# An AdaLN transformer layer with NF4 weights: modulation as rows, LoRA and scales in parts, LayerNorm's first batch on ScalarE

## The chip, the cores and the metric

The kernel runs on one core of one Trainium2 chip. TensorE multiplies matrices into PSUM; VectorE, ScalarE and GpSimd do elementwise work; SyncE issues the DMAs between HBM and SBUF. Each engine runs its own list of instructions in order, and semaphores join the lists. The metric is the time of one execution on the device in microseconds.

## The reference

For eight batches of 256 tokens with 512 features: modulation, LayerNorm, an "attention" block that is linear in its input (so that its three projections and its output projection can be folded into one matrix), a gated MLP with NF4 weights and LoRA, and then a second LayerNorm and a gated MLP with fp16 weights.

```python
mod = (_silu(L0_c) @ L0_wmod).reshape(L0_c.shape[0], 6, 1, -1)
sa, ca, ga, sb, cb, gb = (mod[:, 0], mod[:, 1], mod[:, 2], mod[:, 3], mod[:, 4], mod[:, 5])
...
h = _layernorm(x, axis=-1) * (1 + ca) + sa
x = x + ga * _L0_attn_ref(h, ...)
h = _layernorm(x, axis=-1) * (1 + cb) + sb
x = x + gb * _L0_ffn_ref(h, L0_ffn_W_gate, L0_ffn_W_up, L0_ffn_W_down)
# in _L0_attn_ref, with every W = NF4[codes] * scales and _lin_lora(x, W, A, B) = x W' + (x A') B'
attn = (q + k + v) / 3.0
x1 = x + _lin_lora(attn, W_o, A[3], B_o)
h = jax.nn.silu(g) * u          # g, u: LoRA projections of x1 to 1792
return x1 + _lin_lora(h, W_down, A_down, B_down)
```

## The kernel before

All of it is one program, written out by hand: every engine has a block of calls (`@block.sync`, `@block.gpsimd`, `@block.scalar`, `@block.vector`, `@block.tensor`), and the order of the calls in a block is the order on that engine. The waits are semaphores that count. DMAs are all issued by SyncE into one queue and share 16 DMA engines.

The first 100 us are the stage that the change touches. It does these things side by side.

**Decoding the attention weights.** The codes come in four units u = 0 to 3 (128 of the 512 middle features each; 2048 columns of int32). A polynomial in three factors takes the place of the table of 16 values: VectorE clips the codes for factor f (`clip_a(u, f)`, L741), ScalarE squares them (seven squares for a unit, `square_a(u, i)` with i = 0 to 6, L539), VectorE multiplies the factors together (`product_a(u, f)`, L759/L766 for f = 0, which also brings in the scales, then L727, and L772 in unit 3). Factor 0 needs a unit's first three squares, factor 1 six, factor 2 all seven.

**LoRA.** The LoRA matrices arrive as one tile of 128 x 1472 (`lora_raw`). VectorE splits it into a high and a low fp16 part (L906, L908), SyncE writes both to HBM (`lora_dram`, four writes, semaphore `lora_out`), and reads them back in another arrangement: six pieces for attention (`put_attn`), twelve for the MLP (`put_mlp`). The tiles `lora_raw`, `lora_hi` and `lora_lo` lie where the LayerNorm output `hT` of the first batches is written later, so that output must wait for the writes.

**Folding.** `prep_attn(u)` on TensorE adds LoRA products (L1136, L1139) and, by fp32 identity matmuls, the three decoded projections and the output projection (L1148, L1151); its halves are `prep_lora(u)` and `prep_sums(u)`. ScalarE and VectorE turn the sums into high and low fp16 parts (`attn_high`, `attn_low`), and `fold(u)` multiplies them into the folded matrix (L1123 to L1125).

**Modulation.** silu of the condition times six weight tiles of 1 MB (`wmod` 0 to 5, here in the order sa, ca, sb, cb, ga, gb). The first two are done as columns (`mod_columns(n)`, L1108: the weights are the stationary operand, 8 columns move), which gives `modT` with the features on the partitions. The other four are done as rows (`mod_wide(n, bank)`, L1117: the condition is stationary, 40 wide, and 512 weight columns move), in pairs. `mod_second` (L882) and `mod_gates` (L887) on VectorE copy these.

**LayerNorm.** Two batches form a chunk: VectorE's statistics (`ln_first(c)`, L845 to L863), GpSimd's power and normalisation in place (L448, L455), TensorE's transposes (`ln_transpose(b)`, L1184), then modulation from PSUM (`ln_modulate`: on VectorE L869 for batches 0, 5 and 7, on ScalarE L576 for the others), ScalarE's high half (`ln_high`, L584) and GpSimd's low half (`ln_low`, L461).

The order that matters: VectorE goes `product_a(1, 2)`, `clip_a(2, 2)`, `attn_low(0)`, `mod_second`, `ln_modulate(0, 0)`, `product_a(2, 0)`, a clip, `product_a(2, 1)`, two clips, `attn_low(1)`, `mod_gates`, `ln_first(1)`, `product_a(2, 2)`. TensorE goes `prep_attn(0)`, `mod_wide(2)` and `(3)`, `ln_transpose(0)`, `prep_attn(1)`, `mod_wide(4)` and `(5)`, `ln_transpose(1)`, `fold(0)`, `prep_lora(2)`, `prep_sums(2)`, and later, from 79 us, the X1 matmuls with the folded matrix and then the MLP.

## Time and profile before

| | us |
|---|---|
| median of 3 runs | 867.29 (866.84 to 867.83) |
| profiled execution | 866.57 |
| its span | 864.7 |
| TensorE busy in the span | 842.8 |
| VectorE, ScalarE, GpSimd busy | 464.5, 384.4, 236.2 |

The span is the part of the execution that the profiler records; 1.9 us lie around it. The timeline gives each instruction, or run of like instructions, with its start and length in us and, in brackets, how long the engine was idle before it and what ended that. A line number is that of the helper that issues the instruction, so that `prep_sums` of every unit shows as L1148. An fp32 matmul shows as two instructions. The ends of matmuls include the pipeline's, so rows of one engine overlap a little.

### The profile page before, as it was taken

To read this page: it belongs to the slowest core of one execution; us is meant where nothing else is said; L and a number is where in the kernel's file an instruction comes from. 1 tells how busy PE (TensorE), PEld (TensorE's weight loads), DVE (VectorE), ACT (ScalarE), POOL (GpSimd) and SP (SyncE) were. 2 spreads that over 40 slices of the span, in tenths; PEclk is the share of its full clock that TensorE was granted. 3 is DMA by queue.
4 is the path that set the end of the run, shared out by engine and by line. 5 is a ranking of instruction groups with operands and counts; after the bars stand their busy time and mean duration, and the time that the engine had idled before them with its cause. 6 is when DMAs were issued, how large, how long until landed. Compare 5 with 4: busy or idle time off the path is not lost.

```text
span 864.7 us, 12103 instructions
## 1 busy us (share of the span) xinstructions
PE 842.8 (97%) x3938; PEld 392.5 (45%) x3938; DVE 464.5 (54%) x580; ACT 384.4 (44%) x459; POOL 236.2 (27%) x175
## 2 busy tenths in 40 slices
PE   4899999999999999999999999999999999999998
PEld 4434544444444444444444444444444444444443
DVE  5999857877777565577777168862121222122112
ACT  8897955777777000477777201123203303311320
POOL 2364813222222000222222224433303302311320
PEclk9999999999999999999999999999999999999999
DMA  8894022244433622122220526760120001002001
GB/s 305 336 233 122 1 74 72 69 105 103 98 93 86 159 98 84 38 74 73 74 72 11 209 57 140 150 152 0 30 85 8 1 36 36 0 12 61 0 0 49
DMA packets 57164, 73.54 MB, mean 85 GB/s; under 512 B 38160, under 2 KB 40080, under 8 KB 55600
## 3 DMA queue, kind: packets, MB, share of 16 engines
q1 hardware_dynamic: 57136, 73.18, 30.0%
q8 instruction: 16, 0.26, 0.1%
q14 instruction: 12, 0.10, 0.0%
HBM read 59.81 MB, written 4.96 MB: 75 GB/s over the span
## 4 chain that ended last, share of the span: by engine, by line
PE 92%; DMA 2%; ACT 2%; DVE 2%; SPq 1%; issue 1%; POOL 0%; POOLq 0%; DVEq 0%; ACTq 0%
PE bank L1329 22%; PE bank L1124 18%; PE bank L1125 18%; PE bank L1123 18%; PE lora_bank L1345 10%; PE bank L1117 2%; PE lora_bank L1148 1%; DMA lora_split<-hidden_region 1%; PE lora_bank L1193 1%; ACT scratch_region L576 1%; ACT dequant_region L539 1%; DMA weights_region<-gates 1%; DMA z_region<-in_codes_a 0%; PE bank L1184 0%; PE lora_bank L1151 0%
## 5 line engine op out<-in xcount | busy, mean ns | idle before, releaser
L466 POOL TENSOR_TENSOR hidden_region<-scratch_region,hidden_region 128x512 f32 x112 | 147.1, 1314 | 501.9 <-ACT hidden_region L595 501.9
L987 DVE SCALAR_TENSOR_TENSOR scratch_region<-bank,scratch_region 128x512 f32<-128x512 f32 x112 | 77.3, 691 | 234.8 <-PE bank L1329 146.1
L1329 PE MATMUL bank<-x_region,dequant_region 128*128 (+1 forms) x896 | 194.0, 379 | 0.0
L539 ACT ACTIVATE dequant_region<-dequant_region 128x1536 f32<-128x1536 f32 (+1 forms) x117 | 175.7, 1542 | 3.5 <-DVE dequant_region L741 1.4
L1123 PE MATMUL bank<-x_region,weights_region 128*128 128x512 f16 x448 | 169.8, 379 | 0.0
L1124 PE MATMUL bank<-x_region,weights_region 128*128 128x512 f16 x448 | 169.8, 379 | 0.0
L1125 PE MATMUL bank<-x_region,weights_region 128*128 128x512 f16 x448 | 169.8, 379 | 0.0
L595 ACT ACTIVATE hidden_region<-scratch_region 128x512 f32 (+1 forms) x112 | 70.4, 629 | 195.8 <-DVE scratch_region L987 195.8
L1329 PEld LDWEIGHTS bank<-x_region,dequant_region 128*128 x896 | 87.6, 98 | 105.8 <-issue 0.3
L1345 PE MATMUL lora_bank<-down_weights_region,hidden_region 128*128 128x512 f16 x448 | 97.5, 379 | 0.9 <-DVE weights_region L1079 0.9
L1123 PE MATMUL bank<-down_weights_region,hidden_region 128*128 128x512 f16 x224 | 84.9, 379 | 0.0
L1124 PE MATMUL bank<-down_weights_region,hidden_region 128*128 128x512 f16 x224 | 84.9, 379 | 0.0
L1125 PE MATMUL bank<-down_weights_region,hidden_region 128*128 128x512 f16 x224 | 84.9, 379 | 0.0
L727 DVE SCALAR_TENSOR_TENSOR dequant_region<-dequant_region 128x1536 f32<-128x1536 f32 x42 | 79.4, 1889 | 6.8 <-ACT dequant_region L539 6.7
L710 ACT ACTIVATE scratch_region<-bank 128x512 f32<-128x512 f32 x56 | 33.4, 596 | 90.1 <-PE bank L1329 90.1
L1345 PEld LDWEIGHTS lora_bank<-down_weights_region,hidden_region 128*128 128x128 f16 x448 | 43.8, 98 | 53.9 <-DVE weights_region L1079 1.3
L1124 PEld LDWEIGHTS bank<-x_region,weights_region 128*128 128x128 f16 x448 | 43.8, 98 | 52.9
L1125 PEld LDWEIGHTS bank<-x_region,weights_region 128*128 128x128 f16 x448 | 43.8, 98 | 52.8
L1123 PEld LDWEIGHTS bank<-x_region,weights_region 128*128 128x128 f16 x448 | 43.8, 98 | 51.3
L590 ACT ACTIVATE scratch_region<-bank 128x512 f32<-128x512 f32 x56 | 32.8, 586 | 75.9 <-issue 69.3
L1079 DVE SCALAR_TENSOR_TENSOR weights_region<-lora_bank,weights_region 128x512 f32<-128x512 f32 x16 | 11.1, 691 | 76.7 <-PE lora_bank L1345 65.3
L448 POOL TENSOR_TENSOR constants_region<-constants_region 128x2 f32<-128x2 f32 (+1 forms) x12 | 17.6, 1468 | 68.4 <-DVE constants_region L839 35.7
(136 smaller groups left out, 769.3 us busy)
## 6 DMA issues: line engine op xcount, KB each, us to landing
dequant_region<-in_scales_m SPq DMA_DIRECT2D x28, 384.0 KB, 5.3
z_region<-in_codes_m SPq DMA_DIRECT2D x9, 768.0 KB, 6.6
z_region<-in_x SPq DMA_DIRECT2D x8, 512.0 KB, 4.4
weights_region<-in_x SPq DMA_DIRECT2D x16, 256.0 KB, 2.6
dequant_region<-gates SPq DMA_DIRECT2D x16, 256.0 KB, 6.5
weights_region<-gates SPq DMA_DIRECT2D x16, 256.0 KB, 3.9
out<-weights_region SPq DMA_DIRECT2D x16, 256.0 KB, 2.0
down_weights_region<-in_codes_m SPq DMA_DIRECT2D x5, 768.0 KB, 6.3
```

The source lines that it names most:

```text
L466: pool.tensor_tensor(dst[:, 1], hidden_row[:, s], dst[:, 0], ALU.subtract).then_inc(hid_lo, 1)
L539: act.activation(dst, dst, ACT.Square, bias=bias, scale=scale).then_inc(sq_ready, 1)
L590: return act.activation(hidden_row[:, s], gate_bank[s], ACT.Silu, scale=1.0 / WS)
L595: act.activation(dst[:, 0], hidden_row[:, s], ACT.Copy).then_inc(hid_hi, 1)
L710: act.activation(hidden_row[:, s], gate_bank[s], ACT.Silu).then_inc(silu_done, 1)
L727: return dve.scalar_tensor_tensor(dst, sq, OFFSET[f], dst, ALU.add, ALU.mult)
L987: dve.scalar_tensor_tensor(hidden_row[:, s], up_bank[s], scale, hidden_row[:, s], ALU.mult, ALU.mult)\
L1123: pe.matmul(dst, lhs[0], rhs[0], start=first, stop=False)
L1124: pe.matmul(dst, lhs[0], rhs[1], start=False, stop=False)
L1125: return pe.matmul(dst, lhs[1], rhs[0], start=False, stop=end)
L1329: last = pe.matmul(bk.rearrange("p (t n) -> p t n", t=4), F_gu[:, 2 * i + s, g, k * P:(k + 1) * P], h2T[:, bass.ds(4 * tg, 4), a, k], star ...
L1345: last = pe.matmul(out_bank[j % 2], hid2[:, m, a, j * P:(j + 1) * P], F_d[:, m], start=(m == 0 and a == 0), stop=(m == MT - 1 and a == 1))
```

## The change

The change has five parts.

1. The first two modulation tiles are done as rows too: `mod_wide(0)` and `(1)` in the place of the columns, and `mod_wide(2)` moves ahead of the wait for the LoRA pieces. ScalarE copies the rows out of PSUM (`mod_rows1`) ahead of the first square of unit 1, TensorE transposes them (`mod_turn`, four transposes of 40 rows), and VectorE takes `modT` from there.
2. The LoRA tile comes in two loads, the first 512 columns (attention) and the other 960. Each is split and written to HBM apart: two writes early, four after the loads of x. The first load of the rest is behind `wmod` 2 and the codes of unit 2. The scales of the output projection come in three loads instead of two.
3. `wmod` 2 is loaded ahead of the LoRA pieces.
4. `ln_modulate(0, 0)` goes from VectorE to ScalarE, to the place of `ln_high(0, 0)` behind square 4 of unit 2, with its waits for the LoRA writes (now six, count 96) and for `modT`.
5. GpSimd waits for the last product of unit 3 before `ln_low(1, 1)`.

Cut to its core (declarations of semaphores and unchanged lines are left out):

```diff
@@ -150,6 +150,7 @@
         modB = view(DQ, MT * 2 * H * 2, f32, 2 * 2 * H).rearrange("p (s c n) -> p s c n", s=2, c=2)
+        mod_rows1 = view(HID, 55296, f32, H)
         mod_rows2 = view(HID, 53248, f32, H)
...
@@ -218,7 +220,7 @@
-        LC, AT_TILES = 704, P * 704
+        LA, LC, AT_TILES = 512, 704, P * 704
         lora_row = [lora_dram[a, 0:AT_TILES].rearrange("(r q c) -> r q c", r=R, q=8) for a in range(2)]
@@ -266,27 +268,28 @@
                                  scales_o[h:h + 1, first * H:last * H].partition_broadcast(64)
-                                 .rearrange("p a n -> p (a n)")).then_inc(sco_in[int(first > 0)], 16)
+                                 .rearrange("p a n -> p (a n)")).then_inc(sco_in[first], 16)
             sp.dma_start(sc_q.rearrange("p t s -> p (t s)"), scales_qkv).then_inc(scq_in, 16)
-            sp.dma_start(lora_raw, lora).then_inc(lora_in, 16)
+            sp.dma_start(lora_raw[:, 0:LA], lora[:, 0:LA]).then_inc(lora_in, 16)
             load_scales_o(0, 1)
             load_codes_a(1)
-            load_scales_o(1, 4)
+            load_scales_o(1, 2)
             for a, src in ((0, lora_hi), (1, lora_lo)):
-                sp.dma_start(lora_dram[a, 0:AT_TILES].rearrange("(p c) -> p c", c=LC), src[:, 0:LC])\
+                sp.dma_start(lora_dram[a, 0:AT_TILES].rearrange("(p c) -> p c", c=LC)[:, 0:LA], src[:, 0:LA])\
                     .then_inc(lora_out, 16)
-                sp.dma_start(lora_dram[a, AT_TILES:AT_TILES + R * MT * 384].rearrange("(p n) -> p n", n=768),
-                             src[0:112, LC:LW]).then_inc(lora_out, 16)
+            load_wmod(2)
             load_codes_a(2)
-            sp.wait_ge(lora_out, 64)
+            sp.dma_start(lora_raw[:, LA:LW], lora[:, LA:LW]).then_inc(lora_more, 16)
+            sp.wait_ge(lora_out, 32)
             sp.wait_ge(lora_clear, 3)
@@ -294,13 +297,20 @@
             load_x(1)
-            for n in range(2, 4):
-                load_wmod(n)
+            load_wmod(3)
             load_codes_a(3)
                 load_wmod(n)
+            load_scales_o(2, 4)
             load_x(2)
             load_x(3)
+            sp.wait_ge(lora_split, 4)
+            for a, src in ((0, lora_hi), (1, lora_lo)):
+                sp.dma_start(lora_dram[a, 0:AT_TILES].rearrange("(p c) -> p c", c=LC)[:, LA:LC], src[:, LA:LC])\
+                    .then_inc(lora_out, 16)
+                sp.dma_start(lora_dram[a, AT_TILES:AT_TILES + R * MT * 384].rearrange("(p n) -> p n", n=768),
+                             src[0:112, LC:LW]).then_inc(lora_out, 16)
+            sp.wait_ge(lora_out, 96)
             for g, (a, b) in enumerate(((0, 0), (1, 0), (0, 1))):
@@ -476,6 +486,8 @@
             ln_normalise(1, 1)
+            pool.wait_ge(sq_used, NF * 4)
             ln_low(1, 1, hT)
@@ -603,9 +615,14 @@
                 for i in range(NS):
+                    if (u, i) == (1, 0):
+                        act.wait_ge(mod_done, 2)
+                        act.activation(mod_rows1[0:40], mod_bank[0][0:40, :], ACT.Copy).then_inc(rows1_ready, 1)
                     square_a(u, i)
                     if i == 4 and u == 2:
-                        ln_high(0, 0)
+                        act.wait_ge(lora_out, 96)
+                        act.wait_ge(modT_ready, 2)
+                        ln_modulate(0, 0)
                     if i == (5 if u == 3 else 6):
@@ -759,7 +776,7 @@
                                          sc_q[:, u].unsqueeze(2).broadcast_to([P, 24, BLOCK]), ALU.add, ALU.mult)
-                if u < 2:
+                if u < 3:
                     dve.wait_ge(sco_in[u], 32)
@@ -870,12 +887,12 @@
-            def mod_columns(g):
-                dve.wait_ge(mod_done, 2 * g + 2)
-                src = mod_bank[g][:, 0:8 * NB].rearrange("p (h c b) -> p h c b", h=2, b=NB)
-                dst = modT[:, :, 8 * g:8 * g + 8].rearrange("p b (h c) -> p h c b", h=2)
-                dve.tensor_copy(dst[:, 0], src[:, 0]).then_inc(modT_ready, 1)
-                dve.tensor_scalar(dst[:, 1], src[:, 1], 1.0, None, ALU.add).then_inc(modT_ready, 1)
+            def mod_columns():
+                dve.wait_ge(mod_turned, 1)
+                src = bank[2][:, 0:4 * 40].rearrange("p (c b) -> p c b", b=40)
+                dst = modT[:, :, 0:8].rearrange("p b (h c) -> p h c b", h=2)
+                dve.tensor_copy(dst[:, 0], src[:, :, 0:NB]).then_inc(modT_ready, 1)
+                dve.tensor_scalar(dst[:, 1], src[:, :, 32:32 + NB], 1.0, None, ALU.add).then_inc(modT_ready, 1)
@@ -902,29 +919,32 @@
                 clip_a(0, f)
+            def split_lora(part, done):
+                dve.tensor_scalar(lora_hi[:, part], lora_raw[:, part], LS, None, ALU.mult).then_inc(lora_split, 1)
+                dve.wait_ge(lora_split, done + 1)
+                dve.scalar_tensor_tensor(lora_lo[:, part], lora_raw[:, part], LS, lora_hi[:, part],
+                                         ALU.mult, ALU.subtract).then_inc(lora_split, 1)
             dve.wait_ge(lora_in, 16)
-            dve.tensor_scalar(lora_hi, lora_raw, LS, None, ALU.mult).then_inc(lora_split, 1)
-            dve.wait_ge(lora_split, 1)
-            dve.scalar_tensor_tensor(lora_lo, lora_raw, LS, lora_hi, ALU.mult, ALU.subtract).then_inc(lora_split, 1)
+            split_lora(slice(0, LA), 0)
             product_a(0, 0)
             clip_a(1, 2)
+            dve.wait_ge(lora_more, 16)
+            split_lora(slice(LA, LW), 2)
             product_a(1, 0)
             clip_a(2, 1)
-            mod_columns(0)
+            mod_columns()
             product_a(1, 2)
             mod_second()
-            dve.wait_ge(lora_out, 64)
-            dve.wait_ge(modT_ready, 2)
-            ln_modulate(0, 0)
             product_a(2, 0)
@@ -1099,15 +1119,13 @@
-            def mod_columns(n):
-                pe.wait_ge(wmod_in[n], 16)
+            def mod_turn():
+                pe.wait_ge(rows1_ready, 1)
                 for c in range(KT):
-                    for k in range(KT):
-                        at = (4 * (n % 2) + c) * NB
-                        last = pe.matmul(mod_bank[n // 2][:, at:at + NB], wm[n][:, k, c * P:(c + 1) * P], csT[:, k],
-                                         start=(k == 0), stop=(k == 3))
-                last.then_inc(mod_done, 1)
+                    last = pe.transpose(bank[2][:, 40 * c:40 * c + 40], mod_rows1[0:40, c * P:(c + 1) * P],
+                                        identF[0:40, 0:40])
+                last.then_inc(mod_turned, 1)
@@ -1197,11 +1215,12 @@
             pe.wait_ge(cs_ready, 2)
-            mod_columns(0)
-            mod_columns(1)
+            mod_wide(0, mod_bank[0])
+            mod_wide(1, mod_bank[0])
+            mod_wide(2, mod_bank[1])
+            mod_turn()
             pe.wait_ge(put_attn, 96)
             prep_attn(0)
-            mod_wide(2, mod_bank[1])
             mod_wide(3, mod_bank[1])
```

TensorE from the second modulation tile on, before. `x_region` and `hidden_region` hold the modulation weights, `lora_bank` the sums of `prep_attn`:

```order
L1108 MATMUL bank<-constants_region,x_region 128x8 [waits wmod_in1]
L1108 MATMUL bank<-constants_region,x_region 128x8 x15
L1136 MATMUL lora_bank<-weights_region 128x512 [waits put_attn]
L1136 MATMUL lora_bank<-weights_region 128x512 x2
L1139 MATMUL lora_bank<-weights_region 128x512
L1148 MATMUL lora_bank<-x_region,constants_region 128x512 [waits qkv_acc]
L1148 MATMUL lora_bank<-x_region,constants_region 128x512 x2
L1151 MATMUL lora_bank<-x_region,constants_region 128x512 [waits sq_used]
L1117 MATMUL bank<-hidden_region,constants_region 40x512 [waits wmod_in2]
L1117 MATMUL bank<-hidden_region,constants_region 40x512 x3
L1117 MATMUL bank<-hidden_region,constants_region 40x512 [waits wmod_in3]
L1117 MATMUL bank<-hidden_region,constants_region 40x512 x3
```

And now, from the third tile on (the first two are `mod_wide` calls like it):

```order
L1135 MATMUL bank<-hidden_region,constants_region 40x512 [waits wmod_in2]
L1135 MATMUL bank<-hidden_region,constants_region 40x512 x3
L1126 MATMUL bank<-constants_region,hidden_region 128x40 [waits rows1_ready]
L1126 MATMUL bank<-constants_region,hidden_region 128x40 x3
L1154 MATMUL lora_bank<-weights_region 128x512 [waits put_attn]
L1154 MATMUL lora_bank<-weights_region 128x512 x2
L1157 MATMUL lora_bank<-weights_region 128x512
L1166 MATMUL lora_bank<-x_region,constants_region 128x512 [waits qkv_acc]
L1166 MATMUL lora_bank<-x_region,constants_region 128x512 x2
L1169 MATMUL lora_bank<-x_region,constants_region 128x512 [waits sq_used]
L1135 MATMUL bank<-hidden_region,constants_region 40x512 [waits wmod_in3]
L1135 MATMUL bank<-hidden_region,constants_region 40x512 x3
```

The column matmuls are gone, the `mod_wide` of tile 2 and the transposes (L1126) stand ahead of the wait on `put_attn`, and one `mod_wide` is left behind `prep_attn(0)`.

ScalarE in unit 2 (squares, then the high half of LayerNorm's first batch), before:

```order
L539 ACTIVATE down_weights_region<-down_weights_region 128x2048 [waits sq_ready]
L539 ACTIVATE dequant_region<-dequant_region 128x2048 [waits clip_done]
L584 ACTIVATE hidden_region<-scratch_region 128x4x2x128 [waits ln_mod]
L539 ACTIVATE down_weights_region<-down_weights_region 128x2048 [waits sq_ready]
L539 ACTIVATE dequant_region<-dequant_region 128x2048 [waits sq_ready]
L561 ACTIVATE hidden_region<-lora_bank 128x512 [waits attn_prep]
```

And now:

```order
L551 ACTIVATE down_weights_region<-down_weights_region 128x2048 [waits sq_ready]
L551 ACTIVATE dequant_region<-dequant_region 128x2048 [waits clip_done]
L588 ACTIVATE scratch_region<-lora_bank,constants_region 128x256 [waits ln_T,modT_ready,lora_out]
L588 ACTIVATE scratch_region<-lora_bank,constants_region 128x256
L588 ACTIVATE scratch_region<-bank,constants_region 128x256 x2
L596 ACTIVATE hidden_region<-scratch_region 128x4x2x128 [waits ln_mod]
L551 ACTIVATE down_weights_region<-down_weights_region 128x2048 [waits sq_ready]
L551 ACTIVATE dequant_region<-dequant_region 128x2048 [waits sq_ready]
L573 ACTIVATE hidden_region<-lora_bank 128x512 [waits attn_prep]
```

Four activations stand ahead of the copy to `hidden_region`, and the first of them waits for `ln_T`, `modT_ready` and `lora_out`, ahead of squares 5 and 6 of the unit.

SyncE's issues behind the second codes load, before:

```order
L267 DMA down_weights_region<-in_scales_o 64x1536 x2
L284 DMA lora_split<-hidden_region 128x704 [waits lora_split]
L286 DMA lora_split<-hidden_region 112x768
L284 DMA lora_split<-hidden_region 128x704
L286 DMA lora_split<-hidden_region 112x768
L240 DMA z_region<-in_codes_a 128x2048 [waits clip_done]
L263 DMA weights_region<-lora_split 16x8x256 [waits lora_clear,lora_out]
L263 DMA weights_region<-lora_split 16x8x256 x5
L234 DMA z_region<-in_x 128x2x512 x2
L260 DMA hidden_region<-in_wmod 128x2048 x2
L240 DMA z_region<-in_codes_a 128x2048 [waits clip_done]
L260 DMA dequant_region<-in_wmod 128x2048
```

And now:

```order
L287 DMA lora_split<-hidden_region 128x512 [waits lora_split]
L287 DMA lora_split<-hidden_region 128x512
L262 DMA hidden_region<-in_wmod 128x2048
L242 DMA z_region<-in_codes_a 128x2048 [waits clip_done]
L291 DMA hidden_region<-in_lora 128x960
L265 DMA weights_region<-lora_split 16x8x256 [waits lora_clear,lora_out]
L265 DMA weights_region<-lora_split 16x8x256 x5
L236 DMA z_region<-in_x 128x2x512 x2
L262 DMA hidden_region<-in_wmod 128x2048
L242 DMA z_region<-in_codes_a 128x2048 [waits clip_done]
L262 DMA dequant_region<-in_wmod 128x2048
L262 DMA hidden_region<-in_wmod 128x2048
```

The 128x2048 load of `wmod` 2, the codes and the rest of the LoRA tile are issued ahead of the six pieces (`weights_region<-lora_split`); the other LoRA writes have moved behind the last of the x loads.

## Rows read from the trace of the kernel before

**Rows 1.** The page, part 1: busy us, share of the span and instructions.

```profile
PE 842.8 (97%) x3938; PEld 392.5 (45%) x3938; DVE 464.5 (54%) x580; ACT 384.4 (44%) x459; POOL 236.2 (27%) x175
```

**Rows 2.** Waits of TensorE, whole span: us in total, times, longest us.

```profile
PE lora_bank L1136 <- DMA weights_region<-lora_split: 2.5, 1, 2.5
...
PE lora_bank L1148 <- DVE x_region L727: 1.0, 1, 1.0
```

**Rows 3.** Timeline, TensorE, 12 to 62 us: start, us, engine, line, count, idle before.

```profile
12.91 13.79 PE L1108 MATMUL bank<-constants_region,x_region 128*128 128x8 f32 x64 [12.91 <-DMA x_region<-in_wmod]
...
29.23 1.46 PE L1136 MATMUL lora_bank<-weights_region 128*128 128x512 f16 x3 [2.53 <-DMA weights_region<-lora_split]
...
30.91 4.76 PE L1148 MATMUL lora_bank<-x_region,constants_region 128*128 128x512 f32 x6
...
36.47 7.06 PE L1117 MATMUL bank<-hidden_region,constants_region 128*40 128x512 f32 x16
...
43.46 0.66 PE L1184 MATMUL lora_bank<-constants_region,z_region 128*128 128x128 f32 x4
...
45.25 2.74 PE L1148 MATMUL lora_bank<-x_region,constants_region 128*128 128x512 f32 x6
...
52.24 3.60 PE L1117 MATMUL bank<-hidden_region,constants_region 128*40 128x512 f32 x8
...
61.34 2.84 PE L1148 MATMUL lora_bank<-x_region,constants_region 128*128 128x512 f32 x6 [1.03 <-DVE x_region L727]
```

**Rows 4.** Timeline, VectorE, 34 to 62 us.

```profile
34.46 0.16 DVE L863 TENSOR_SCALAR constants_region<-constants_region 128x4 f32<-128x4 f32 x1
...
43.57 0.74 DVE L882 TENSOR_SCALAR hidden_region<-bank,constants_region 40x512 f32<-40x512 f32 x1 [0.81 <-PE bank L1117]
...
49.91 2.29 DVE L727 SCALAR_TENSOR_TENSOR x_region<-down_weights_region,x_region 128x2048 f32<-128x2048 f32 x1
...
54.99 0.68 DVE L826 TENSOR_TENSOR hidden_region<-lora_bank,hidden_region 128x512 f16<-128x512 f32 x1
...
55.88 0.68 DVE L887 COPY hidden_region<-bank 40x512 f32<-40x512 f32 x1 [0.21 <-PE bank L1117]
...
59.54 2.35 DVE L727 SCALAR_TENSOR_TENSOR x_region<-dequant_region,x_region 128x1536 f32<-128x1536 f32 x2
```

**Rows 5.** Timeline, ScalarE, 19 to 84 us.

```profile
19.77 1.89 ACT L539 ACTIVATE down_weights_region<-down_weights_region 128x2048 f32<-128x2048 f32 x1
...
23.07 1.91 ACT L539 ACTIVATE dequant_region<-dequant_region 128x2048 f32<-128x2048 f32 x1 [1.40 <-DVE dequant_region L741]
...
26.69 7.29 ACT L539 ACTIVATE dequant_region<-dequant_region 128x2048 f32<-128x2048 f32 x4
...
46.63 1.06 ACT L584 ACTIVATE hidden_region<-scratch_region 128x1024 f16<-128x1024 f32 x1 [0.46 <-DVE scratch_region L869]
...
82.00 1.91 ACT L576 ACTIVATE scratch_region<-lora_bank,constants_region 128x256 f32<-128x256 f32 x4
```

**Rows 6.** By line (ns min/median/max): L455; timeline: L461; L772 from 72.3 to 73.5.

```profile
L455 POOL TENSOR_SCALAR z_region<-z_region,constants_region x16: 760/766/3936, 38.1 to 105.8; 128x512 f32<-128x512 f32 x16
...
70.56 2.41 POOL L461 TENSOR_TENSOR hidden_region<-scratch_region,hidden_region 128x1024 f16<-128x1024 f32 x1 [3.59 <-ACT hidden_region L584]
...
L772 DVE SCALAR_TENSOR_TENSOR x_region<-down_weights_region,x_region x1: 2608/2608/2608, 70.9 to 70.9; 128x512 f32<-128x512 f32 x1
```

**Rows 7.** Stretches (last: clock, DMA share, GB/s); chain; landing of the issue at 31.5.

```profile
0.00:24.00 24.00, 11.09 (x53) 11.12 (x53) 15.23 (x14) 19.06 (x16) 5.70 (x11) 1.00 0.89 318
24.00:29.00 5.00, 2.70 (x13) 2.61 (x13) 4.63 (x5) 5.00 (x4) 0.00 (x0) 1.00 0.45 122
29.00:45.00 16.00, 15.77 (x39) 5.84 (x40) 13.67 (x23) 14.00 (x10) 9.47 (x5) 1.00 0.99 395
...
26.68 2.51 DMA weights_region<-lora_split
...
z_region<-in_x SPq DMA_DIRECT2D x1, 512.0 KB, 22.2
```

7 lines of the change are left out of this document (4 added, 3 removed).

## The prediction

> **What bounds the kernel now.** I read the page's busy times first: TensorE works 842.8 of 864.7 us [rows 1], so a gain has to take work off TensorE, let it start sooner, or close a wait. Its waits come next: behind the 12.91 us for the first modulation weights [rows 3] the longest are 2.5 us for the rearranged LoRA rows and 1.0 us before `prep_sums(2)` [rows 2]. Everything that the change touches lies before 100 us, so I followed TensorE's instructions there [rows 3], then what VectorE, ScalarE and GpSimd do beside it [rows 4 to 6], and the transfers [rows 7]. TensorE has no gap between 29.23 and 61.3, which makes it look like the bound. But at 61.34 it was VectorE's product of unit 2 that ended last, and that product stands behind a fixed row on VectorE: the copy of the gate rows at 55.88, LayerNorm's second chunk, then the product at 59.54 [rows 4]. I call this **the meeting point**: the copy starts when TensorE has done `mod_wide(5)` (it waited 0.21 us for that) and VectorE has done `attn_low(1)` (54.99 + 0.68 = 55.67). From the copy's start to TensorE's 61.34 are 5.46 us. Behind 61.34 TensorE waits for nothing of 1 us any more [rows 2], and only one wait of GpSimd is changed there. So the shift of the meeting point is the shift of the end.
>
> **Part 1, the modulation as rows.** Before, the 64 instructions of the column matmuls take 13.79 us from 12.91, 0.215 us each [rows 3]. They go. Two `mod_wide` calls of 8 instructions each take their place; such an instruction takes 7.06/16 = 0.44 us in the row at 36.47, twice that at the low clock. Which clock? In the row at 29.23 three 512-column matmuls take 1.46 us, 0.43 us each and the last one's end (512 columns in 0.43 us is 1.2 GHz), and the rise to 2.4 GHz shows within the row at 30.91: six instructions in 4.76 us against 2.74 us at 45.25, 2.0 us more. With 1.9 us of LoRA matmuls before it, the low level lasted about 5 us from the restart. The column matmuls had run for 13.8 us before it without a rise, so a level that never rises in this stretch is the bound on the slow side. The LoRA load is 0.49 MB shorter, at 318 GB/s [rows 7] up to 1.5 us, so the first weights land near 11.6 instead of 12.9. Five us at 0.85 us (6 instructions), then 10 at 0.44: done at 21.0 (bounds: 18.6 if it rises at once, 25.3 if never). `mod_wide(2)` and four transposes follow, in time in which TensorE would wait anyway. So 3.5 us of TensorE work leave the stretch behind the LoRA wait.
>
> **Part 2, the copy of the rows on ScalarE.** It stands ahead of the first square of unit 1 and waits for both `mod_wide` calls; behind it are queued all squares of unit 1. Before, that square began at 19.77 [rows 5]. Now the copy ends at 21.7 (no row shows it on ScalarE; VectorE's copy of as many gate values took 0.68 us [rows 4]). Seven squares at 7.29/4 = 1.82 us end at 34.4, against 33.98 before, since a wait of 1.4 us for the clip at 23.07 disappears (the codes land sooner) [rows 5]. Two copies from PSUM (0.55 us each) and five squares of unit 2 (9.1 us) bring ScalarE to its new LayerNorm step at **44.6**.
>
> **Part 3, LoRA and scales in parts.** The first write back to HBM is 0.26 MB rather than 0.71, but the six LoRA pieces now queue behind 2.6 MB (`wmod` 2, codes of unit 2, the rest of the LoRA rows) where they had 1.05 MB ahead. In the old order the queue ran at 0.45 of its share from 24 to 29 us [rows 7]; that slack is filled. The wait for the pieces ends near 28 instead of 29.23: 8.3 MB are issued up to and with them, 318 GB/s for 24 us are 7.63 MB, the other 0.67 take 1.7 us, and a piece lands 2.5 us after its issue into an empty queue [rows 7]; to within 1.5 us. Whatever it gives, TensorE then runs `prep_attn(0)` and `mod_wide(3)` and stops at `ln_transpose(0)`, which needs GpSimd's first two normalised tiles. Those come at 38.10 + 3.94 + 0.77 = 42.8 (the first tile took 3936 ns, the others mostly 766 [rows 6]); LayerNorm's statistics before them stay at 34.5 [rows 4], because VectorE now splits the rest of LoRA (1.7 us) just where it had waited. TensorE therefore waits some 6 us and gains only 43.46 - 42.8 = 0.6 us. From there to the end of `mod_wide(5)` are 12.4 us [rows 3]: **55.3**. After a wait the clock may be low again. Bounds: nothing, or 5 us at half speed, 2.5 us. The nearest row is the restart at 29.23, behind a 2.5 us wait, which began low; I take 2.5: **57.8**.
> The Trainium skill, "TensorE: Matmul & The Clock Gate", What's actually happening, says that the array's clock goes back to 1.2 GHz after an idle stretch. By that rule the 57.8 stands; without it 55.3. No row before shows a fall from the high level.
>
> **Part 4, LayerNorm's first batch on ScalarE.** VectorE loses four instructions (1.9 us) and the wait of 0.81 us before 43.57 [rows 4], and reaches unit 2's first product near 43.4, 3 us sooner. But the next product, at 49.91, needs the sixth square of unit 2, and ahead of that square ScalarE now has: a wait for the transposes (43.9 to 44.8), a wait for **all six LoRA writes**, four activations (1.91 us) and the copy (1.06) [rows 5]. The four late writes are issued behind both x loads. Bytes through them are 15.55 MB (codes 4.2, `wmod` 6.3, x 2.1, scales 1.1, LoRA 1.85); by 24 us 318 GB/s times 24 = 7.63 are moved, the rest at the 395 GB/s of 29 to 45 ends at 24 + 20.1 = 44.1; and landing takes the same 2.5 us [rows 7]. So **46.6**, with bounds 44.6 (no latency beyond the bytes) and 53.7 (where the last x load landed before, issued at 31.5 plus 22.2, behind small LoRA rows). From there: 2.9 (LayerNorm), 1.8 (square), and VectorE's 55.67 - 49.91 = 5.8 to the end of `attn_low(1)`. To it comes GpSimd's low half: it starts as soon as the high half is there, with VectorE idle, takes up to 2.4 us, and the square is ready after 1.8. At 70.9 a 512-column product took 2608 ns instead of 678 beside such a GpSimd step [rows 6]. I take 0.5 us. Sum: 46.6 + 2.9 + 1.8 + 0.5 + 5.8 = **57.6**.
> The Trainium skill, "SBUF — State Buffer", Who interferes with whom, says that of VectorE and GpSimd the one that starts second is held until the first is done. The row at 70.9 agrees.
>
> **Part 5, GpSimd's new wait** keeps `ln_low(1)` (and behind it `ln_low(2)` and the power step of chunk 2) until VectorE's last product, near 71.6. It takes away the 1.9 us above; TensorE, however, is busy with six identity matmuls until 73.5, so it gains 0.1 us. `ln_low(1)` is needed only by the first X1 matmul at 79.2. The MLP's LoRA pieces, now issued from 47 instead of 33, are needed near 99.
>
> **The sum.** The meeting point moves from 55.88 to the later of 57.8 and 57.6, so +1.9, less 0.1: +1.8 us. The profiled execution took 866.57 (span 864.7 and 1.9 around it) and would take 868.4; the median of the runs is 0.7 above it, 867.29, so **869.1**. A measurement here can tell about 0.2%, 1.7 us.
>
> **Rivals.**
> (a) *No net change*: the late writes land by 45 and the clock stays high. Then TensorE is done at 55.3 and VectorE at 44.8 + 11.0 = 55.8, the meeting point stays: 867.2, 866.7 to 868.3. For it: the transfers have no idle stretch left, and my 2.5 us of latency may be too much. Against: both must hold; either alone leaves 57.6 to 57.8. It decides at a landing of the writes at 45 us.
> (b) *The writes or the first rows are late*: landing at 50 gives 50 + 11.0 = 61.0, +5.1, 872.4; rows never at the high level put ScalarE 4.3 us later, 871.4. For it: the last x load took 22.2 us with small rows in flight [rows 7]. Against: in the new order the small rows come behind it.
> (c) *Faster*: the clock rises at once in the first `mod_wide`, ScalarE never waits for it, everything lands in time, GpSimd costs nothing. ScalarE's step starts at 43.4 at the soonest, plus 10.5 is 53.9; TensorE must also be under its 55.3, which needs the 3.94 us normalise (other tiles 0.77) to find VectorE off SBUF. With 53.9 the end moves -2.0, 865.3.
> (d) *It does not do what it says*: the removed VectorE step was no part of the bound, since GpSimd's tiles and TensorE hold the meeting point. That is the upper part of (a).
>
> **How the numbers follow.** Forecast, 868.3 to 870.5 around 869.1: 0.50, of which a little over half lies beyond 0.2%. (a) with (d) 0.25, all within 0.2%. (b) 0.19, slower. (c) 0.06. So slower 0.28 + 0.19 = 0.47, same 0.22 + 0.25 = 0.47, faster 0.06. The range leaves out the fast part of (c) with a sliver of (a), and half of (b): 866.8 to 872.2.
>
> **What would show it.** Right: TensorE waits about 6 us before `ln_transpose(0)` for GpSimd and has 0.85 us identity matmuls behind it; ScalarE waits near 45 to 47 for a transfer into `lora_split`; VectorE idles from 47 to 51. Wrong: no such wait of ScalarE (part 4 falls, (a)); 512-column matmuls at 0.22 us at 44 (part 3's 2.5 us falls); normalised tiles well before 42 (c); the copy of rows far from 21.7 (part 1).

## The result, and the profile after the change

| | kernel before | changed kernel |
|---|---|---|
| median of 10 runs each | 866.79 us | 870.56 us |
| lowest to highest | 866.0 to 867.83 | 868.82 to 871.93 |
| ratio, 95% interval | | 1.0042 [1.0033, 1.005] |
| profiled execution: its time, its span | 866.57, 864.7 | 868.82, 867.0 |

The changed kernel is slower by 0.42%. The median is 1.5 us above the 869.1 predicted, inside the range of 866.8 to 872.2; as a change it is +3.8 us on the medians of these runs where +1.8 was forecast. The profiled execution is its fastest one. It shows +2.3 us of span where the medians differ by +3.8, so it holds only a part of the explanation; the rest is the matter of the second group of experiments.

The page, part 1, beside [rows 1]. TensorE has 4.7 us less work and yet ends later:

```profile
PE 838.1 (97%) x3894; PEld 381.6 (44%) x3894; DVE 460.4 (53%) x578; ACT 386.9 (45%) x464; POOL 233.8 (27%) x175
```

TensorE's waits from 34 to 76 us (in total, times, longest). Before there was only the second of these, with 1.0 us [rows 2]:

```profile
PE lora_bank L1202 <- POOL z_region L465: 4.3, 1, 4.3
PE lora_bank L1166 <- DVE x_region L744: 3.0, 1, 3.0
PE bank L1141 <- DVE hidden_region L904: 0.2, 1, 0.2
```

TensorE's timeline, the answer to [rows 3] (start, us, engine, line, count, idle before):

```profile
11.71 8.51 PE L1135 MATMUL bank<-x_region,constants_region 128*40 128x512 f32 x16 [11.71 <-DMA x_region<-in_wmod]
...
28.89 1.46 PE L1154 MATMUL lora_bank<-weights_region 128*128 128x512 f16 x3 [3.96 <-DMA weights_region<-lora_split]
...
42.65 1.11 PE L1202 MATMUL lora_bank<-constants_region,z_region 128*128 128x128 f32 x4 [4.33 <-POOL z_region L465]
...
52.77 3.60 PE L1135 MATMUL bank<-hidden_region,constants_region 128*40 128x512 f32 x8
...
64.27 2.84 PE L1166 MATMUL lora_bank<-x_region,constants_region 128*128 128x512 f32 x6 [3.04 <-DVE x_region L744]
```

Both row products are done at 20.2, the LoRA pieces are there at 28.9 and the transposes start at 42.65, 0.8 us sooner than before. But `prep_sums(2)` starts at 64.27 against 61.34, +2.93. ScalarE and VectorE, the answers to [rows 5] and [rows 4], show why:

```profile
43.22 1.90 ACT L551 ACTIVATE dequant_region<-dequant_region 128x2048 f32<-128x2048 f32 x1
48.04 1.02 ACT L588 ACTIVATE scratch_region<-lora_bank,constants_region 128x256 f32<-128x256 f32 x2 [2.92 <-DMA lora_split<-hidden_region]
48.95 1.02 ACT L588 ACTIVATE scratch_region<-bank,constants_region 128x256 f32<-128x256 f32 x2
50.00 1.06 ACT L596 ACTIVATE hidden_region<-scratch_region 128x1024 f16<-128x1024 f32 x1
50.97 1.89 ACT L551 ACTIVATE down_weights_region<-down_weights_region 128x2048 f32<-128x2048 f32 x1
```

```profile
52.89 2.53 DVE L744 SCALAR_TENSOR_TENSOR x_region<-down_weights_region,x_region 128x2048 f32<-128x2048 f32 x1 [6.26 <-ACT down_weights_region L551]
...
58.81 0.67 DVE L904 COPY hidden_region<-bank 40x512 f32<-40x512 f32 x1
...
62.46 2.35 DVE L744 SCALAR_TENSOR_TENSOR x_region<-dequant_region,x_region 128x1536 f32<-128x1536 f32 x2
```

ScalarE reaches its new LayerNorm step at 45.1 and stands there for 2.92 us, until the late LoRA writes have landed at 48.0. LayerNorm (2.93 us) and the sixth square follow, VectorE idles 6.26 us for that square, and the meeting point (the gate-row copy) moves from 55.88 to 58.81. The chain of the window 20 to 75 us (start, us, what; pieces under 0.1 us are left out) passes through the writes:

```profile
28.90 3.29 SPq L309
32.24 2.13 SPq L311
34.42 2.13 SPq L309
36.59 11.42 DMA lora_split<-hidden_region
48.04 1.94 ACT scratch_region L588 x4
```

The four write instructions take SP 3.3, 2.1, 2.1 and 1.8 us. In the kernel before, ahead of the bulk of the loads, the four writes took 0.3 to 0.4 us each (the last of them, of the same size as the two at L311, from SP's timeline of before):

```profile
13.81 0.43 SPq L286 DMA_DIRECT2D lora_split<-hidden_region  x1
```

The slow issue alone does not explain the late landing: from 29 to 38.4 us, while these four are issued, the DMA engines move 421 GB/s. The stretches of the changed kernel, with DMA share and GB/s as the last two numbers, show where the bytes lost time:

```profile
24.00:28.00 4.00, 0.92 (x6) 0.32 (x4) 3.06 (x5) 4.00 (x4) 0.00 (x0) 1.00 1.20 129
...
36.00:40.00 4.00, 2.32 (x6) 0.47 (x4) 4.00 (x6) 3.39 (x3) 3.90 (x2) 1.00 1.00 419
40.00:44.00 4.00, 1.35 (x7) 1.35 (x8) 4.00 (x6) 4.00 (x3) 4.00 (x3) 0.75 1.02 234
```

The DMA engines are busy throughout (share 1.00 to 1.20), but from 24 to 28 us, while the six small LoRA pieces are on their way (they land by 28.89), they move 129 GB/s, and from 40 to 44 only 234. Over 24 to 47 us they move 326 GB/s on the average. The bytes thin out from 47.2 us, and ScalarE's wait ends at 48.04.

Of the 2.93 us, 2.3 are left in the span. TensorE's LoRA tiles begin 2.75 us later (133.73 against 130.98), and a wait of TensorE for the gate rows at 630 to 633 us, which was 0.85 us long before and is 0.40 now, gives back another 0.45 (the kernel before, then the changed one):

```profile
630.82 12.26 PE L1345 MATMUL lora_bank<-down_weights_region,hidden_region 128*128 128x512 f16 x56 [0.85 <-DVE weights_region L1079]
```

```profile
633.12 12.26 PE L1364 MATMUL lora_bank<-down_weights_region,hidden_region 128*128 128x512 f16 x56 [0.40 <-DVE weights_region L1099]
```

### The profile page after: what moved, and what is told of

It reads as the page before. It is cut to its first block, busy times and chain, and to the rows that moved or that the text cites. A ratio compares the mean times of both kernels' runs of the same rounds, so it can differ in the third digit from the quotient of the medians.

```text
span 867.0 us, 12025 instructions
## 1 busy us (share of the span) xinstructions
PE 838.1 (97%) x3894; PEld 381.6 (44%) x3894; DVE 460.4 (53%) x578; ACT 386.9 (45%) x464; POOL 233.8 (27%) x175
## 4 chain that ended last, share of the span: by engine, by line
PE 88%; DMA 3%; ACT 3%; DVE 2%; SPq 2%; issue 1%; POOL 0%; POOLq 0%; DVEq 0%; ACTq 0%
PE bank L1348 22%; PE bank L1142 18%; PE bank L1143 18%; PE bank L1141 18%; PE lora_bank L1364 10%; DMA z_region<-in_codes_a 1%; DMA lora_split<-hidden_region 1%; ACT scratch_region L588 1%; DVE x_region L744 1%; PE lora_bank L1211 1%; SPq L309 1%; PE lora_bank L1166 1%; ACT dequant_region L551 1%; DMA weights_region<-gates 0%; PE bank L1202 0%
```

## The experiments

Theory A ("W" in the texts written ahead of the runs): the late landing of the LoRA writes sets the meeting point, whichever engine waits for it. Rivals: the place of LayerNorm's step on ScalarE, the GpSimd interference, the new wait of GpSimd. All runs were timed in five rounds beside the kernel before; medians of before beside them lie between 866.6 and 867.1.

| kernel | median us (n) | ratio to before, 95% | span |
|---|---|---|---|
| changed kernel again | 869.1 (5) | 1.0036 [1.0023, 1.005] | 867.2 |
| norm back on VectorE | 868.91 (10) | 1.0032 [1.0022, 1.0041] | 867.1 |
| high half later | 866.56 (11) | 1.0006 [0.9995, 1.0017] | 864.6 |
| writes early | 866.5 (11) | 0.9998 [0.9989, 1.0007] | 864.6 |
| before + GpSimd wait | 866.42 (11) | 0.9997 [0.9988, 1.0006] | 864.8 |
| 0.5 MB ahead of the writes | 871.45 (5) | 1.0056 [1.0042, 1.0069] | 869.5 |
| filled wait | 869.35 (8) | 1.0028 [1.0017, 1.0038] | 867.3 |
| 0.5 MB ahead, filled wait | 870.97 (6) | 1.0041 [1.0029, 1.0054] | 870.2 |
| writes early, `mod_wide(4)` earlier | 868.21 (12) | 1.0011 [1.0002, 1.0019] | 866.1 |
| before + rows alone | 866.04 (11) | 0.999 [0.9981, 0.9999] | 863.8 |
| before + earlier product | 865.39 (11) | 0.9988 [0.9979, 0.9997] | 863.4 |
| writes early, `mod_wide(4)` and product earlier | 864.18 (7) | 0.9972 [0.9961, 0.9984] | 862.4 |

**Changed kernel again.** No edit.

> The changed kernel itself, once more, as the base of the next run on the same chip. Theory W: the six LoRA writes land near 48 and ScalarE waits for them again; 869 to 871. Its runs spread over 3 us where those of before spread over 1.8, which W puts down to the landing time, since that is now on the path without slack.

The landing (ScalarE's step at 48.03), the meeting point (58.80) and `prep_sums(2)` (64.26) come back to within 0.02 us. Other starts do not: the transposes begin at 42.09 instead of 42.65. One of the five runs took 871.14, the others 868.8 to 869.5, so that the median is 2.5 us above the kernel before, not 3.8. The expectation put the spread down to the landing time; the two profiled landings are alike.

**LayerNorm's first batch back on VectorE**, everything else as changed (the first piece is ScalarE's, the second VectorE's):

```diff
-                        act.wait_ge(lora_out, 96)
-                        act.wait_ge(modT_ready, 2)
-                        ln_modulate(0, 0)
+                        ln_high(0, 0)
...
             mod_second()
+            dve.wait_ge(lora_out, 96)
+            dve.wait_ge(modT_ready, 2)
+            ln_modulate(0, 0)
```

> The changed kernel with LayerNorm's first batch modulated on VectorE again, at its old place, with the wait for all six writes; everything else as changed. Theory W (the late landing is the cost, whichever engine waits for it): VectorE stands from 43 to 48, then the modulation (1.9 us) and 9.2 us to the end of attn_low(1), near 59: 870 to 871 us. Rival M (the move to ScalarE, which is full of squares, is the cost): 867, as before.

VectorE now stands where ScalarE stood, to the same moment (VectorE's timeline):

```profile
47.94 0.99 DVE L884 TENSOR_SCALAR scratch_region<-lora_bank,constants_region 128x256 f32<-128x256 f32 x2 [5.35 <-DMA lora_split<-hidden_region]
...
58.83 0.67 DVE L902 COPY hidden_region<-bank 40x512 f32<-40x512 f32 x1
```

The meeting point is the same within 0.02 us. While the landing is late, the move to ScalarE, the change's most visible part, is worth nothing either way. The expectation of 870 to 871 was at least 1.1 us too high for the median; 4 of the 10 runs lie at 870.2 to 871.3.

**The wait for the writes, and what needs it, behind square 6** on ScalarE. LayerNorm's four activations stay where they are; they write to scratch, and only the copy (`ln_high`, which `False` leaves out of the call) into the LoRA rows' place needs the writes.

```diff
-                        act.wait_ge(lora_out, 96)
                         act.wait_ge(modT_ready, 2)
-                        ln_modulate(0, 0)
+                        ln_modulate(0, 0, False)
+                    if i == 6 and u == 2:
+                        act.wait_ge(lora_out, 96)
+                        ln_high(0, 0)
```

> The changed kernel, but ScalarE no longer waits for the six LoRA writes ahead of square 5 of unit 2: the four activations of LayerNorm's first batch stay where they are, and the wait and the copy into the area that the writes read from come behind square 6. Theory W (the wait for the late writes holds the squares, the squares hold VectorE's product): the sixth square is ready near 49 instead of 52.8, VectorE reaches the end of attn_low(1) near 55, and the meeting point goes to TensorE's end of mod_wide(5), 56.1, against 55.9 in the kernel before: 867.0 us, within 0.5 of before. Rival T (TensorE's 4.3 us wait for GpSimd's tiles and the low clock after it are the cost): nothing moves, 869 to 871.

ScalarE's stall is gone, and in the profiled execution and the median so is the loss; 3 of the 11 runs still lie at 868.7 to 870.1. ScalarE's timeline:

```profile
44.67 1.00 ACT L588 ACTIVATE scratch_region<-lora_bank,constants_region 128x256 f32<-128x256 f32 x2
...
50.07 1.05 ACT L597 ACTIVATE hidden_region<-scratch_region 128x1024 f16<-128x1024 f32 x1
```

**The writes ahead of the fifth modulation weight** in SP's queue (the whole loop of four writes is moved), ScalarE as changed:

```diff
             load_codes_a(3)
+            sp.wait_ge(lora_split, 4)
+            for a, src in ((0, lora_hi), (1, lora_lo)):
...
             for n in range(4, 6):
                 load_wmod(n)
...
             load_x(3)
-            sp.wait_ge(lora_split, 4)
-            for a, src in ((0, lora_hi), (1, lora_lo)):
...
```

> The changed kernel with the four late LoRA writes issued ahead of modulation tiles 4 and 5, the scales and the last x loads. Theory W: they land near 37 to 39, ScalarE goes from square 4 (done near 45) straight into LayerNorm's batch, the sixth square is ready near 50, VectorE is through attn_low(1) near 56: 867.0 us, within 0.6 of before. Rival T: 869 to 871, since TensorE waits for the same tiles.

Again no stall of ScalarE, and no loss in the median (4 of the 11 runs lie at 867.3 to 868.1). In both kernels the meeting point is 0.4 to 0.5 us later than before (56.32, 56.42), and TensorE's end of `mod_wide(5)` sets it (idle of 0.91 and 0.29 us before the copy), while the span is 0.1 us shorter than before: the wait at 630 us gives that half microsecond back.

**The kernel before with the wait of GpSimd alone:**

```diff
             ln_normalise(1, 1)
+            pool.wait_ge(sq_used, NF * 4)
             ln_low(1, 1, hT)
```

> The kernel before with only the change's wait of GpSimd ahead of its low half of batch 1. Theory W and my sum: VectorE's last product of unit 3 takes 0.7 us instead of 2.6, but TensorE is busy until then, so 0.1 us are gained: 866.7, within 0.1% of before. Rival G (that stall was on the path): 865.0.

No effect on the end, within 0.1%. It does what it is for (VectorE's four products take 2.48 us here and in the changed kernel instead of 4.41), but TensorE has work then.

**0.5 MB more ahead of the late writes**, a plain copy from HBM to HBM:

```diff
+            sp.dma_start(spare, wmod[0, :, 0:1024]).then_inc(spare_in, 16)
             sp.wait_ge(lora_split, 4)
             for a, src in ((0, lora_hi), (1, lora_lo)):
```

> The changed kernel with one more transfer of 0.5 MB, from HBM to HBM, issued ahead of the four late LoRA writes; nobody reads it. Theory W: the landing moves from 48.0 by what 0.5 MB take at the queue's rate (1.3 us at 395 GB/s, up to 2.6 where reading and writing HBM both count), and ScalarE's step, VectorE's product, the meeting point and the end move by the same: 1.3 to 2.6 us over the changed kernel. Rival T (TensorE's wait for GpSimd): no move.

Landing and meeting point move by the same 0.66 us (48.69, 59.46), as theory A wants, though by half of the 1.3 us that I gave as the least. The time rose by 2.35 us, the span by 2.3, which is inside my 1.3 to 2.6 by luck. The remaining 1.65 us stand right behind the meeting point. TensorE's timeline, and its stretches 64 to 72 (third number from the end: granted clock):

```profile
64.91 4.20 PE L1169 MATMUL lora_bank<-x_region,constants_region 128*128 128x512 f32 x6 [3.04 <-DVE x_region L747]
```

```profile
64.00:68.00 4.00, 3.09 (x5) 1.35 (x6) 3.73 (x4) 3.16 (x3) 3.90 (x2) 0.78 1.06 247
68.00:72.00 4.00, 4.00 (x13) 1.65 (x12) 1.72 (x3) 2.25 (x4) 2.54 (x4) 0.79 0.62 137
```

The six identity matmuls take 4.20 us where the changed kernel's take 2.84: behind the 3.04 us wait TensorE's clock had gone to its lower level. In the changed kernel's two profiled executions the clock stayed at 1.00 behind the same wait. That gave **theory B**: the 3 us wait that the late meeting point opens before `prep_sums(2)` lowers the clock in some executions and not in others, and this is the difference between the profiled +2.3 and the medians' +3.8. The kernel with 0.5 MB has one run of five at 869.72 (mean clock 0.996 where the others have 0.993 and 0.994), which is the changed kernel's 869.1 and the 0.66.

**The wait filled**, in the changed kernel: the four LoRA matmuls of unit 2 run four times (the first three results are overwritten; the second argument closes their accumulation):

```diff
-            prep_attn(2)
+            for _ in range(4):
+                prep_lora(2, _ < 3)
+            prep_sums(2)
             fold(1)
```

> The changed kernel, with the four LoRA matmuls of unit 2 run four times instead of once ahead of prep_sums(2) (the first three times their result is overwritten), so that TensorE works through about 2.6 of the 3.0 us that it waits there; nothing that another engine needs comes sooner or later. Theory (TensorE's clock falls behind this wait in some executions and not in others, and that splits the changed kernel's runs into 868.8 to 869.8 and 870.4 to 871.9): prep_sums(2) still begins at 64.3, the granted clock is 1.0 from 64 to 72, all runs lie at 868.6 to 869.8 with a median near 869.0. Rival (the spread has another origin, the transfers for one): as many runs above 870.4 as before, median 869.1 to 870.5. Second rival (more TensorE work slows VectorE or costs clock elsewhere): above 870.5.

Seven of eight runs lie at 868.5 to 869.7, one at 870.75. The changed kernel had 7 of its 15 above 870.4. This points the way theory B says and against the rival, but with eight runs it is no proof (if both had the same share, so large a difference would come up about one time in eight), and no unfilled changed kernel ran beside it. And the profile shows what was not filled: another wait of 1.7 us before `fold(0)`'s last column, which also hangs on the gate rows.

**The same fill with the 0.5 MB ahead.** (Edit: both of the above.)

> The kernel with 0.5 MB more ahead of the late writes, with the same fill of the wait before prep_sums(2). Without the fill it took 871.45, of which I put 0.66 us down to the later landing and 1.65 us to the clock, 0.78 of full speed from 64 to 72 us. Theory: with the fill the granted clock there is 1.0 and only the 0.66 us are left above the changed kernel: 869.8, span 867.9, prep_sums(2) at 64.9. Rival (the 1.65 us are contention from the additional transfer, or come from elsewhere): 871.0 to 871.6, clock under 0.9 again or six identity matmuls still at 4.2 us.

Missed: 870.97, and a span of 870.2 in the profiled execution, which is the slowest of its six. This time the writes landed at 50.20, not at 48.69, the meeting point was 60.98, and the clock fell one wait earlier, before the fold, ahead of the fill:

```profile
61.70 0.61 PE L1144 MATMUL bank<-hidden_region 128*128 128x512 f16 x1 [3.52 <-DVE hidden_region L907]
...
67.37 2.74 PE L1169 MATMUL lora_bank<-x_region,constants_region 128*128 128x512 f32 x6
```

```profile
60.00:64.00 4.00, 2.29 (x6) 0.88 (x7) 4.00 (x7) 4.00 (x3) 0.00 (x0) 0.68 0.98 313
```

The fill, begun at the lower level, was no longer done when VectorE's product was ready, and cost time itself. So the run does not decide what it was made for. It does show that a landing behind so many queued bytes varies by 1.5 us between two kernels whose instructions are alike up to it (why is open), and that the clock falls behind whichever wait has become long, not only before `prep_sums(2)`.

**The writes early and `mod_wide(4)` ahead of the first transposes**, so that TensorE works while GpSimd normalises (the writes are moved as above; TensorE's part of the edit):

```diff
             mod_wide(3, mod_bank[1])
+            mod_wide(4, row_bank)
             ln_transpose(0, xin[:, 0])
             prep_attn(1)
             pe.wait_ge(modT_ready, 2)
-            mod_wide(4, row_bank)
             mod_wide(5, row_bank)
```

> The changed kernel with the late writes ahead of the fifth modulation weight, and mod_wide(4) ahead of the first transposes on TensorE, where it waits for GpSimd; the product of unit 2 stays where it is. Theory (with the writes early VectorE sets the meeting point, near 56.2, and TensorE has time to spare there, so the 1.1 us that the best kernel gains over the early writes plus the moved product need both moves together): 866.2 to 866.6, the same as the early writes alone (866.5), TensorE at the end of mod_wide(5) near 54.5. Rival (TensorE's work in the wait is worth something by itself, through a clock that stays high or through the folds behind the meeting point): 865.0 to 865.8.

Here I expected 866.2 to 866.6 and got 868.21. The meeting point is where it was before (55.89; expected 56.2). But TensorE, done earlier, now waits 3.04 us before `prep_sums(2)`, where the kernel with the early writes alone waits 1.02, and the profiled execution shows the lower clock behind it:

```profile
61.34 4.54 PE L1166 MATMUL lora_bank<-x_region,constants_region 128*128 128x512 f32 x6 [3.04 <-DVE x_region L744]
```

```profile
60.00:64.00 4.00, 2.66 (x4) 1.16 (x5) 4.00 (x4) 3.58 (x3) 3.90 (x2) 0.79 1.02 231
64.00:68.00 4.00, 4.00 (x12) 1.65 (x11) 1.45 (x3) 1.82 (x3) 2.96 (x4) 0.79 0.31 74
```

`prep_sums(2)` starts at 61.34, to the digit where it starts before, and its six matmuls take 1.70 us longer (4.54 against 2.84). The fastest of the twelve runs is 866.16, where I put the kernel; nine are over 1.3 us above it. Nothing that this stretch waits for was late here; the clock was low. This is the clearest case for theory B.

The mean granted clock that is on record for every timed execution supports the first half of theory B, that the slower executions are those with less clock:

| kernel | lower times (clock) | higher times (clock) |
|---|---|---|
| before, all runs | all (0.999 to 1.000) | none |
| changed, 15 runs | 8 at 868.8 to 869.8 (0.994 to 0.996) | 7 at 870.4 to 871.9 (0.992 to 0.994) |
| writes early, `mod_wide(4)` earlier | 2 at 866.2 to 866.9 (0.998) | 10 at 867.3 to 869.4 (0.993 to 0.995) |
| high half later | 8 at 866.3 to 867.0 (0.995 to 0.996) | 3 at 868.7 to 870.1 (0.992 to 0.994) |
| writes early | 7 at 865.7 to 866.7 (0.996) | 4 at 867.3 to 868.1 (0.994) |

0.002 of 868 us are 1.7 us of full clock. Only the groups of one kernel can be compared so: the granted clock does not count the low level ahead of the first rise (in the kernel before it reads 1.00 from 29 to 45 us [rows 7], where six identity matmuls take 4.76 us instead of 2.74 [rows 3]). The kernel before spreads over 865.8 to 868.6 us with its clock at 0.999 to 1.000, so the clock is not the only source of spread. And a mean over the span does not say where the clock was low. The last two kernels have the higher group as well, and their wait before `prep_sums(2)` is only 1.0 us; there TensorE, behind its 3.8 us wait for GpSimd, sets the meeting point. So the place of the loss in the changed kernel's slower executions is not shown.

**The kernel before with part 1 alone** (both first products as rows, their copy on ScalarE, four transposes; `mod_wide(2)` stays behind `prep_attn(0)`, and the excerpt shows TensorE's part):

```diff
             pe.wait_ge(cs_ready, 2)
-            mod_columns(0)
-            mod_columns(1)
+            mod_wide(0, mod_bank[0])
+            mod_wide(1, mod_bank[0])
+            mod_turn()
```

> The kernel before with part 1 of the change alone: the first two modulation products as rows, copied on ScalarE ahead of the first square of unit 1, turned by four transposes; loads, writes and LayerNorm as before. Theory (this part only shortens TensorE's work inside a wait, and the meeting point is set by VectorE): both products end near 21.4, TensorE waits some 6 to 7 us for the LoRA rows at 29.2, the meeting point stays at 55.9 within 0.3: 866.6, 866.2 to 867.3. Rival 1 (the copy holds back ScalarE's squares of unit 1, about 0.5 to 1 us by 34): 867.2 to 867.7. Rival 2 (the longer wait costs clock behind 29.2, and TensorE becomes the later one at the meeting point): 867.5 to 869.

Faster by 0.1% of the time, 1.0 us on the medians and 0.9 on the spans, just below my 866.2 to 867.3. The theory was wrong in one point: it is TensorE that ends last at the meeting point here, as in the kernel before (VectorE waits 0.21 us for it in both), so work saved on TensorE moves it. TensorE waits 6.6 us for the LoRA rows, and starts on them at 29.42; the lower clock level ends sooner behind them (first row; 4.76 us before [rows 3]), and the gate-row copy (55.26) comes 0.62 us sooner, `prep_sums(2)` 0.61:

```profile
31.10 3.96 PE L1151 MATMUL lora_bank<-x_region,constants_region 128*128 128x512 f32 x6
...
60.73 2.84 PE L1151 MATMUL lora_bank<-x_region,constants_region 128*128 128x512 f32 x6 [1.03 <-DVE x_region L732]
```

**The kernel before with unit 2's third product ahead of LayerNorm's second statistics** on VectorE:

```diff
-            ln_first(1)
             product_a(2, 2)
+            ln_first(1)
```

> The kernel before with only the product of unit 2, factor 2, ahead of LayerNorm's second chunk. Theory W with the meeting point: the 1.0 us that TensorE waits for that product at 61.3 goes, TensorE's own work binds behind it: 865.7 us, 1.0 below before. Rival: the normalised tiles of the second chunk then come too late for the transposes at 74.5 and nothing is gained: 866.7.

`prep_sums(2)` starts at 59.96 without a wait, 1.38 us sooner, and the time falls by 1.2. The 3.1 us of LayerNorm statistics between the meeting point and the product that TensorE waits for were in the way.

**All three moves in the changed kernel:** the writes early, `mod_wide(4)` ahead of the transposes, that product earlier.

> The changed kernel with three edits: the late writes ahead of modulation tile 4, mod_wide(4) ahead of the first transposes (in TensorE's wait for GpSimd), and VectorE's product of unit 2, factor 2, ahead of LayerNorm's second chunk instead of behind it. Theory W with the meeting point: TensorE is through mod_wide(5) near 52.3, VectorE through attn_low(1) near 55.4, the product's first part near 57.8 instead of 61.2, and from there ScalarE's squares of unit 3 bind: the last product of unit 3 ends near 71 instead of 73.5. 864.4 us, 2.3 below before. Rival P (the first 100 us are bound by TensorE's own work): 866.5, no gain.

864.18 us, the fastest kernel here: 2.4 us under the kernel before beside it, and 5 to 6 under the changed one. `prep_sums(2)` starts at 58.54; TensorE's longest wait from 34 to 76 us is 1.6 us, and the clock is 1.00 from 36 us on:

```profile
56.88 0.39 PE L1141 MATMUL bank<-hidden_region 128*128 128x512 f16 x1 [1.63 <-DVE hidden_region L904]
...
58.54 2.84 PE L1166 MATMUL lora_bank<-x_region,constants_region 128*128 128x512 f32 x6
```

**TensorE's waits and its clock**, from all the profiled executions with a wait of 1.6 us or more there. The clock behind a wait is the granted clock of the four-microsecond stretches that hold the work behind it.

| wait of TensorE | where | clock behind it |
|---|---|---|
| 1.6 to 2.7 us, 6 waits | norm back (2.0 GpSimd, 2.2 fold), filled wait (2.7 GpSimd, 1.7 fold), early `mod_wide(4)` (1.6, its weights), all three moves (1.6 fold) | 1.00 in all |
| 3.0 to 3.1 us, 6 waits | `prep_sums(2)` in the changed kernel (twice), norm back, 0.5 MB, early `mod_wide(4)`; GpSimd in 0.5 MB filled | 1.00 in four; 0.78 (0.5 MB), 0.79 (early `mod_wide(4)`) |
| 3.5 to 4.3 us, 6 waits | GpSimd in the changed kernel (twice), high half later, writes early, 0.5 MB; fold in 0.5 MB filled | 0.64 to 0.78 in the lowest stretch of each |

These are the waits from 34 to 76 us. Behind the wait for the LoRA pieces near 25 us, 3.0 to 4.2 us long in the changed kernels, the clock was below 1.00 in all of them (0.50 to 0.72 from 28 to 32 us).

## Why the prediction held in direction and was too small

- **The meeting point sets the end: right.** It moved by 2.93 us and `prep_sums(2)` by the same 2.93; with 0.5 MB ahead both moved by 3.6. Of a small delay, about half a microsecond comes back at the gate rows' wait at 630 us, which I had not priced (by "the shift of the meeting point is the shift of the end" 2.93 us should have come, and 2.3 did).
- **Part 1: right in its sum, not in one term.** Both products were done at 20.2 (21.0 predicted, 18.6 to 25.3), the weights landed at 11.7 (11.6). I took 5 us at the low level. The 16 instructions took 8.51 us where 16 at the high level take 7.06 [rows 3], and half speed for about 3 us makes that difference. (The rows of before give nearer 6 us than 5: 1.7 us of LoRA matmuls from 29.23 to 30.91 and 4.0 us at half speed for the 2.0 us lost behind them.) Without the move of `mod_wide(2)` part 1 alone is worth 1.0 us, 0.6 of it at the meeting point.
- **Part 2: right.** Copy done at 20.8 (21.7), ScalarE at its LayerNorm step at 45.1 (44.6); three short waits (0.49, 0.26 and 0.61 us) took the lead back and half a microsecond more.
- **Part 3: the place right, the size too large, and without effect.** TensorE waited 4.3 us (6 predicted) until 42.65 (42.8). Its clock was low behind that wait, as predicted; from there to the end of `mod_wide(5)` it took 13.7 us, 1.3 more than the 12.4 at full clock, not 2.5. So TensorE was ready near 56.4, not 57.8, and VectorE alone set the meeting point. The LoRA pieces were there at 28.9 (28 predicted). The Trainium skill, "TensorE: Matmul & The Clock Gate", What's actually happening, says that an idle stretch puts the clock back and that the moment of the transition varies from run to run; the table of waits agrees with both (the clock fell behind all six waits of 3.5 us or more, and behind two of the six of 3.0 to 3.1 us).
- **Part 4: the step that was mis-sized.** The writes landed at 48.0, not at 46.6 (bounds 44.6 and 53.7; by my own bytes the lower one is 44.1). The bytes were counted right: the 324 GB/s that the trace shows for the first 48 us make 15.55 MB, which is my sum. Their rate was not. I took 395 GB/s from 24 us on and said that the slack of 24 to 29 us would be filled; its time was filled, at 129 GB/s. With 326 GB/s from 24 to 47 us the bytes ended near 47.3 instead of 44.1, 3.2 us later, and the landing followed 0.7 us behind them instead of 2.5. Two errors of the sum thus cancelled in part, which is luck. The four instructions also took 9.4 us to issue where I had reckoned with short ones, but from 29 to 38.4 us, while they were issued, the queue moved 421 GB/s. Why the rate fell from 40 to 44 us no run tests. From the landing on the sum was right to 0.3 us: 2.93 for LayerNorm (2.9), 1.92 to VectorE's product (1.8), 0.24 in VectorE's product beside GpSimd's low half (2.53 against 2.29 us; 0.5 predicted), 5.68 for the rest (5.8). Meeting point 58.81 instead of 57.6. Writes early and high half later show that this landing carried the whole loss of the profiled pair.
- **Part 5: right.** The GpSimd wait alone changed nothing that can be measured (0.1 us predicted).
- **What was missing: the clock at the meeting point.** I asked what TensorE's clock does behind the GpSimd wait, which was off the path in the end, and not behind the wait at `prep_sums(2)`, which was on it. A later meeting point makes that wait 3.0 us long, and in the profiles of two kernels 1.4 to 1.7 us more are lost there. That this accounts for the 1.5 us between the profiled pair and the medians fits the sizes, the lower mean clock of the slower executions, and the filled kernel's runs. No profiled execution of the changed kernel itself shows it, since neither of the two had the fall; to that extent it is inferred. A later landing in the slower executions is not ruled out either: it was at 47.9 to 48.1 in the four profiled executions without the 0.5 MB in which an engine waits for it, but the two with the 0.5 MB lie 1.5 us apart.
- **Rivals.** (a), no net change, fell on its condition: the writes did not land by 45. (b) was half right: the writes were late, though by 1.4 us rather than 3.4. (c), a gain, asked for everything in time; the kernel with all three moves shows what lay behind it (-2.4 us), but it needed the product's move, which the change does not make. (d) fell in its result, but its premise held: before, the chain up to 55.85 us runs through TensorE alone, and VectorE waited 0.21 us for it at the meeting point, so that the removed step of VectorE was not on the path. The wait that replaced it is on it now.

## What to carry to other kernels

When work moves to an engine that is free, look at what it waits for there: here the step was cheap on either engine, and its wait for a late HBM write in front of a queue of squares cost the whole loss of the profiled pair. Issue such writes ahead of the bulk loads, or wait for them only at the instruction that reuses their space. And where the engine that bounds the kernel is made to wait, price the clock behind the wait as well as the wait, in the place where its work is on the path; TensorE work moved out of such a stretch went with a slower kernel here (1.0011 of the kernel before, against 0.9998 with the early writes alone).
